# Attention of 16 heads on one core: products of 32-row head groups, fp32 probabilities times zero-padded V in four column strips

### Which function is being tuned?

```python
def attention(q, k, v, mask, Wq, bq, Wk, bk, Wv, bv, Wo, bo):   # B=32, T=S=128, DIM=128, 16 heads of 8
    qh, kh, vh = proj(q, Wq, bq), proj(k, Wk, bk), proj(v, Wv, bv)
    score = einsum('bhtd,bhsd->bhts', qh, kh) / sqrt(8)
    score = where(mask[:, None] == 0, -60000.0, score)
    attn = softmax(score, axis=-1)
    out = einsum('bhts,bhsd->bhtd', attn, vh)
    return out.transpose(0, 2, 1, 3).reshape(B, -1, 128) @ Wo.T + bo

x = x + attention(layernorm(x), ctx, ctx, mask, ...)
h = layernorm(x)
rw = route(h)                        # 8 of 64 experts for a token, weights sum to 2.5
x = x + sum_e rw[e] * mlp_e(h) + mlp_shared(h)
```

### What does the change do?

Heads are spread over the partitions so that each group of 32 rows holds four heads of eight rows, one for each of the four products `j` of a batch, and each score product uses 32 rows (`group`); the selectors zero what doesn't belong, and the copies of Q by head are gone. Probabilities stay in fp32 in four buffers. V is held in fp32 in blocks of 32 columns with eight of them filled and the others zero, and beside it stands a tile of ones in the same pattern. A batch is then multiplied with V and with the ones in 32 fp32 products with 32 output partitions each (a column strip), which give the heads already transposed and, beside them, the sums. ScalarE copies both from PSUM, VectorE inverts the sums, and GpSimd multiplies. The transposes of the output are gone; the columns of `wv`, the rows of `wo` and `bv` are put in the new order of heads.

```diff
@@ -28,7 +28,7 @@
 HQ = 4
 UH = 8
 NU = CB * NH // UH
-VW = DK + 1
+VZ = 4 * (4 * DK + DK)
 RR = NE * EI // 128
...
@@ -114,17 +113,16 @@
         k_hi, k_lo = sb("k_hi", [128, CB, T], F16), sb("k_lo", [128, CB, T], F16)
 
 
-        q_st = sb("q_st", [128, 2, HQ, 4, T], F16)
-        q_all = sb("q_all", [128, 4 * T], F16)
+        q_st = sb("q_st", [128, 2, 4, T], F16)
         k_st = sb("k_st", [128, 2, 4, T], F16)
         v_st = sb("v_st", [128, CB, D], F32)
-        v_s = sb("v_s", [128, CB, NH, 2, VW], F16)
+
+
+        v_z, ones_z = sb("v_z", [128, CB, HQ, VZ], F32), sb("ones_z", [128, VZ], F32)
         negmax = sb("negmax", [128, 128], BF16)
         max_rows = sb("max_rows", [128, T], BF16)
-        p_s = sb("p_s", [128, 2, UH * T], F32)
-        p_hi, p_lo = sb("p_hi", [128, 2, UH * T], F16), sb("p_lo", [128, 2, UH * T], F16)
-        rsum = sb("rsum", [128, NH], F32)
-        o_n = sb("o_n", [128, NH, DK], F32)
+        p_s = sb("p_s", [128, 4, UH * T], F32)
+        o_raw = sb("o_raw", [128, 2, T], F32)
...
@@ -310,11 +303,10 @@
 
             g.memset(ones_b[:, :], 1.0).then_inc(s_prep, 1)
             g.memset(negmax[:, :], 0.0).then_inc(s_prep, 1)
-            g.memset(v_s[:, :, :, 0, :], 1.0).then_inc(s_prep, 1)
-            g.memset(v_s[:, :, :, 1, :], 0.0).then_inc(s_prep, 1)
             g.memset(row_sel[:, :, :], 1.0).then_inc(s_pc, 1)
             g.memset(minus_half[:, :], -0.5).then_inc(s_pc, 1)
-            pool.wait_ge(s_pc, 2)
+            g.memset(ones_z[:, :], 0.0).then_inc(s_pc, 1)
+            pool.wait_ge(s_pc, 3)
 
             def deviation(c):
                 pool.wait_ge(s_var, c + 1)
...
@@ -327,6 +319,8 @@
             g.tensor_copy(ident_h[:, :], ident).then_inc(s_prep, 1)
             for h in range(HQ):
                 g.tensor_scalar(row_sel[:, h, :], row_sel[:, h, :], amask[:, h:h + 1], None, ALU.mult).then_inc(s_prep, 1)
+            g.memset(ones_z[:, :].rearrange("p (j w) -> p j w", j=HQ)[:, :, 0:DK], 1.0).then_inc(s_prep, 1)
+            g.memset(v_z[:, :, :, :], 0.0).then_inc(s_prep, 1)
 
...
@@ -340,25 +334,15 @@
                 g.tensor_tensor(x2[:, bass.ds(c * CT, CT)].rearrange("p (b d) -> p b d", b=CB), x_in[:, :, :], bo_b,
                                 ALU.add).then_inc(s_xb, 1)
 
-            def v_bias(c, staged):
+            def v_spread(c, staged):
+
                 wait(pool, s_b6, staged)
-                g.tensor_tensor(v_st[:, :, :], v_st[:, :, :], bv_s[:, :].unsqueeze(1).to_broadcast([128, CB, D]),
-                                ALU.add).then_inc(s_vb, 1)
-
-            def v_low(c):
-                wait(pool, s_vb, c + 1)
-                wait(pool, s_vh, c + 1)
-                g.tensor_tensor(v_s[:, :, :, 1, 0:DK], v_st[:, :, :].rearrange("p b (h e) -> p b h e", h=NH),
-                                v_s[:, :, :, 0, 0:DK], ALU.subtract).then_inc(s_v, 1)
-
-            def probs_low(c, u):
-
-                n = NU * c + u
-                wait(pool, s_ph, n + 1)
-                wait(pool, s_pv, n - 1)
-                half = slice(CT, 2 * CT)
-                g.tensor_tensor(p_lo[:, u % 2, half], p_s[:, u % 2, half], p_hi[:, u % 2, half],
-                                ALU.subtract).then_inc(s_plp, 1)
+                wait(pool, s_pv, CB * c)
+                for b in range(CB):
+                    ins = g.tensor_tensor(v_z[:, b, :, :].rearrange("p g (j w) -> p g j w", j=HQ)[:, :, :, 0:DK],
+                                          v_st[:, b, :].rearrange("p (g j e) -> p g j e", g=HQ, j=4),
+                                          bv_s[:, :].rearrange("p (g j e) -> p g j e", g=HQ, j=4), ALU.add)
+                ins.then_inc(s_v, 1)
 
             def low_part(c, low, high, full, ready, signal, picked):
...
@@ -381,6 +365,11 @@
                 pool.wait_ge(s_var2, c + 1)
                 wait(pool, s_xn2, c)
                 g.tensor_tensor(rstd2[:, :], var2[:, :], minus_half[:, :], ALU.pow).then_inc(s_rs2, 1)
+
+            def norm_heads(c, b):
+                wait(pool, s_or, CB * c + b + 1)
+                wait(pool, s_wo, c)
+                g.tensor_tensor(o_t[:, b, :], o_raw[:, 0, :], o_raw[:, 1, :], ALU.mult).then_inc(s_on, 1)
 
...
@@ -506,48 +497,24 @@
             def stack_q(c, b, place=MAIN):
                 n = CB * c + b
                 wait(act, s_qs, n + 1)
-                wait(act, s_qsa, n)
-                wait(act, s_qsv, n)
-                a.activation(q_all[:, :], place[0], ACT.Copy).then_inc(place[1], 1)
-
-            def separate_q(c, b, done):
-
-                n = CB * c + b
                 wait(act, s_sts, 2 * n - 2)
-                wait(act, s_b6, done)
-                for h in range(QA):
-                    ins = a.activation(q_st[:, b % 2, h, :, :].rearrange("p j t -> p (j t)"), q_all[:, :], ACT.Copy,
-                                       scale=qmask[:, h:h + 1])
-                ins.then_inc(s_qsa, 1)
+                a.activation(q_st[:, b % 2, :, :].rearrange("p j t -> p (j t)"), place[0], ACT.Copy).then_inc(place[1], 1)
 
             def high_weights(c, u):
                 piece = NU * (c - 1) + u
                 act.wait_ge(s_w[u % WB], 16 * ((c - 1) * (NU // WB) + (u // WB + 1)))
                 a.activation(w_hi[:, bass.ds(piece * PC, PC)], w_in[:, u % WB, :], ACT.Copy).then_inc(s_whi, 1)
 
-            def high_v(c):
-                act.wait_ge(s_vb, c + 1)
-                wait(act, s_pv, NU * c)
-                a.activation(v_s[:, :, :, 0, 0:DK], v_st[:, :, :].rearrange("p b (h e) -> p b h e", h=NH),
-                             ACT.Copy).then_inc(s_vh, 1)
+            def copy_heads(c, b):
+                wait(act, s_pv, CB * c + b + 1)
+                wait(act, s_on, CB * c + b)
+                a.activation(o_raw[:, :, :].rearrange("p k t -> p (k t)"), bank(7)[:, T:3 * T], ACT.Copy).then_inc(s_oc, 1)
 
             def exp(c, u):
                 n = NU * c + u
                 wait(act, s_st, n + 1)
-                wait(act, s_plv, n - 1)
-                wait(act, s_plp, n - 1)
-                a.activation(p_s[:, u % 2, :], bank(2 + 2 * (u % 2), 2), ACT.Exp, scale=DK ** -0.5).then_inc(s_exp, 1)
-
-            def high_probs(c, u):
-                n = NU * c + u
-                act.wait_ge(s_exp, n + 1)
-                wait(act, s_pv, n - 1)
-                a.activation(p_hi[:, u % 2, :], p_s[:, u % 2, :], ACT.Copy).then_inc(s_ph, 1)
-
-            def copy_ot(c, b, place=MAIN):
-                wait(act, s_ot, CB * c + b + 1)
-                wait(act, s_wo, c)
-                a.activation(o_t[:, b, :], place[0][:, 0:T], ACT.Copy).then_inc(place[1], 1)
+                wait(act, s_pv, CB * c + u // 2 - 1)
+                a.activation(p_s[:, u % 4, :], bank(2 + 2 * (u % 2), 2), ACT.Exp, scale=DK ** -0.5).then_inc(s_exp, 1)
...
@@ -754,16 +706,6 @@
                 wait(dve, s_xt, c)
                 normalise(xn, lambda b: x_in[:, b, :], mv, rstd, s_xn)
 
-            def separate_q(c, b, done):
-
-                n = CB * c + b
-                wait(dve, s_sts, 2 * n - 2)
-                wait(dve, s_b6, done)
-                for h in range(QA, HQ):
-                    ins = v.tensor_scalar(q_st[:, b % 2, h, :, :].rearrange("p j t -> p (j t)"), q_all[:, :],
-                                          qmask[:, h:h + 1], None, ALU.mult)
-                ins.then_inc(s_qsv, 1)
-
             def row_max(c, u):
                 n = NU * c + u
                 half = u % 2
@@ -780,20 +722,9 @@
                 wait(dve, s_st, n - 1)
                 v.tensor_copy(max_rows[p0:p0 + 64, :], bank(7)[p0:p0 + 64, 0:T]).then_inc(s_rows, 1)
 
-            def probs_low(c, u):
-                n = NU * c + u
-                wait(dve, s_ph, n + 1)
-                wait(dve, s_pv, n - 1)
-                v.tensor_tensor(p_lo[:, u % 2, 0:CT], p_s[:, u % 2, 0:CT], p_hi[:, u % 2, 0:CT],
-                                ALU.subtract).then_inc(s_plv, 1)
-
-            def norm_heads(c, b):
-                wait(dve, s_pv, NU * c + 2 * b + 2)
-                wait(dve, s_ot, CB * c + b)
-                o = bank(7)[:, 256:256 + NH * VW].rearrange("p (h e) -> p h e", e=VW)
-                link(v.reciprocal(rsum[:, :], o[:, :, DK]))
-                v.tensor_tensor(o_n[:, :, :], o[:, :, 0:DK], rsum[:, :].unsqueeze(2).to_broadcast([128, NH, DK]),
-                                ALU.mult).then_inc(s_on, 1)
+            def invert_sums(c, b):
+                wait(dve, s_oc, CB * c + b + 1)
+                v.reciprocal(o_raw[:, 1, :], o_raw[:, 1, :]).then_inc(s_or, 1)
 
             def x2_chunk(c):
...
@@ -1068,21 +982,26 @@
                 wait(pe, place[1], done)
                 select(place[0], b, (q_hi, q_lo), q_sel, s_qs)
 
-            def scores(c, u):
+            def group(p, b, i, j):
+
+                h = 2 * p + i
+                return (q_st[32 * h:32 * h + 32, b % 2, j, :], k_st[32 * h:32 * h + 32, b % 2, j, :],
+                        slice(j * T, (j + 1) * T))
+
```

(166 more changed lines are left out.)

20 lines of the change are left out of this document (2 added, 18 removed), and 7 rows, old and new, of the table USES.

### Where does the old version spend its time?

How to read it: one execution, slowest core, us unless ns; L and a number is a source line. 1 busy time by engine, 2 the same in 40 slices (tenths; PEclk the granted TensorE clock), 3 DMA queues, 4 the chain that set the end, 5 groups by cost and what they waited for, 6 DMA issues and landing times.

```text
span 1230.7 us, 28054 instructions
## 1 busy us (share of the span) xinstructions
PE 1134.6 (92%) x7600; PEld 563.9 (46%) x7600; DVE 878.3 (71%) x1680; ACT 686.7 (56%) x1149; POOL 659.7 (54%) x592
## 2 busy tenths in 40 slices
PE   5988887878878899999999999999999999999998
PEld 3555554545545434444444444444444444444443
DVE  3699999889998697666666666666666666666665
ACT  4766666666665545555555555555555555555554
POOL 5476565655653345555555555555555555555554
PEclk8998988889888799999999999999999999999999
DMA  4011111111100000000000000000000000000000
GB/s 158 19 52 29 53 45 48 51 33 47 46 6 2 1 1 0 0 1 0 0 9 0 0 9 0 0 9 0 0 0 9 0 0 9 0 0 9 0 0 17
DMA packets 25705, 20.29 MB, mean 16 GB/s; under 512 B 2000, under 2 KB 25424, under 8 KB 25552
## 3 DMA queue, kind: packets, MB, share of 16 engines
q1 hardware_dynamic: 25680, 19.97, 5.6%
HBM read 17.86 MB, written 2.10 MB: 16 GB/s over the span
## 4 chain that ended last, share of the span: by engine, by line
PE 68%; DVE 20%; issue 7%; POOL 2%; ACT 1%; DVEq 1%; ACTq 0%; POOLq 0%
PE ps L1266 19%; PE ps L1267 19%; PE ps L1268 19%; PE ps L1281 6%; DVE negmax L773 4%; DVE q_st L763 2%; DVE p_lo L787 1%; DVE xn L743 1%; DVE score L822 1%; PE ps L1081 1%; POOL p_lo L360 1%; PE ps L1145 1%; PE ps L1055 1%; DVE cmp_a L848 1%; PE ps L1085 1%
## 5 line engine op out<-in xcount | busy, mean ns | idle before, releaser
L441 POOL TENSOR_TENSOR q_st<-q_st 128x512 f16<-128x512 f32 x368 | 426.8, 1160 | 387.3 <-ACT q_st L666 370.2
L661 ACT ACTIVATE p_s<-ps 128x512 f32<-128x512 f32 x368 | 220.0, 598 | 381.1 <-PE ps L1268 380.7
L953 DVE TENSOR_TENSOR p_s<-p_s,ps 128x512 f32<-128x512 f32 x368 | 252.9, 687 | 223.7 <-PE ps L1268 152.9
L962 DVE TENSOR_TENSOR q_st<-p_s,ps 128x512 f32<-128x512 f32 x352 | 241.9, 687 | 60.2 <-DVE p_s L953 39.7
L1266 PE MATMUL ps<-x2t_hi,w_hi 128*128 (+1 forms) x736 | 280.5, 381 | 1.9 <-ACT rwt L576 1.2
L1267 PE MATMUL ps<-x2t_lo,w_hi 128*128 (+1 forms) x736 | 280.0, 380 | 0.0
L1268 PE MATMUL ps<-x2t_hi,w_lo 128*128 (+1 forms) x736 | 279.8, 380 | 0.0
L666 ACT ACTIVATE q_st<-q_st 128x512 f16<-128x512 f32 x368 | 228.9, 622 | 10.6 <-DVE q_st L962 8.6
L360 POOL TENSOR_TENSOR p_lo<-p_s,p_hi 128x512 f16<-128x512 f32 x64 | 80.5, 1257 | 133.0 <-ACT p_hi L545 132.8
L1266 PE MATMUL ps<-q_st,w_hi 128*128 128x512 f16 x368 | 139.6, 379 | 7.2 <-POOL q_st L441 6.4
L1268 PE MATMUL ps<-q_st,w_lo 128*128 128x512 f16 x368 | 139.5, 379 | 0.0
(11 more groups left out here) (139 smaller groups left out, 1507.0 us busy)
## 6 DMA issues: line engine op xcount, KB each, us to landing
w_in<-w_all_dram SPq DMA_DIRECT2D x48, 184.0 KB, 2.4
x_in<-x_dram SPq DMA_DIRECT2D x8, 256.0 KB, 3.1
c_in<-ctx_dram SPq DMA_DIRECT2D x8, 256.0 KB, 3.6
m_in<-mask_dram SPq DMA_DIRECT2D x8, 256.0 KB, 2.8
out_dram<-xn SPq DMA_DIRECT2D x8, 256.0 KB, 2.3
onehot_s<-onehot_dram SPq DMA_DIRECT2D x1, 1408.0 KB, 7.5
sel_s<-sel_dram SPq DMA_DIRECT2D x1, 512.0 KB, 4.6
cst<-consts_dram SPq DMA_DIRECT2D x1, 100.0 KB, 3.3
```

Source lines behind the costliest of these rows:

```text
L441: g.tensor_tensor(h_lo[:, k % 2, :], h_f[:, k % 2, :], h_hi[:, k % 2, :], ALU.subtract).then_inc(s_hl, 1)
L661: a.activation(sg[:, k % 2, :], bank(k % 2), ACT.Silu).then_inc(s_sg, 1)
L953: v.tensor_tensor(gu[:, k % 2, :], sg[:, k % 2, :], bank(2 + k % 2), ALU.mult).then_inc(s_gup, 1)
L962: v.tensor_tensor(h_f[:, k % 2, :], gu[:, k % 2, :], bank(4 + k % 2), ALU.mult).then_inc(s_h, 1)
```

### How long did it take before?

| | before |
|---|---|
| median of 3 runs | 1233.2 us (1232.65 to 1234.9) |
| span of the profiled execution | 1230.7 us |
| busy TensorE / VectorE / ScalarE / GpSimd | 1134.6 / 878.3 / 686.7 / 659.7 us |
| expert stage, 500 to 1231 us | TensorE busy 723.00 of 731 us, granted clock 1.00 |
| attention stage, 190 to 250 us | TensorE 48.59, VectorE 55.85, ScalarE 38.88, GpSimd 36.18 of 60 us; clock 0.90 |

### Did it help?

Slower: a run takes 6.4% more time than it did.

| | before | after |
|---|---|---|
| median | 1232.9 us (4 runs, 1232.0 to 1234.9) | 1312.2 us (4 runs, 1311.4 to 1312.5) |
| ratio | | 1.0639, 95% interval 1.0624 to 1.0654 |
| span of the profiled execution | 1230.7 us | 1310.4 us |
| busy TensorE / VectorE / ScalarE / GpSimd | 1134.6 / 878.3 / 686.7 / 659.7 us | 1178.2 / 781.6 / 600.5 / 575.0 us |
| first product with the routing weights (the expert stage) starts at | 416.29 us | 495.78 us |

The change is 6.4% slower. The expert stage starts 79.5 us later, and the span is 79.7 us longer, so all of the loss is in the attention stage. An inner chunk now takes 62.9 us where it took 50.7 (means of five). The first fence has the busy time of each engine in one of them, the lines that answer to the earlier trace rows.

What follows compares the result with a forecast made beforehand. VectorE was taken to bound the attention stage, with TensorE the bound after the change. 1233.2 us - 53 (seven and a half chunks, 7 us each) + 6 (head) = 1186 us, between 1163 and 1222.

Steps and rivals of the forecast that it cites:

- VectorE's work falls to about 35 us per chunk: Attention stage: dropping subtractions (7.6 us), Q copies (6.2) and normalisations (about 2), adding reciprocals (3.5), takes VectorE from 47.38 to about 35 us.
- The products with V cost 2.2 us per batch if four column strips run side by side: TensorE, attention stage: 32 fp32 products per batch in four overlapping strips take 8 x 0.275 us, 9 to 10 us per chunk.
- The score products with 32 rows save about 3 us per chunk: TensorE, attention stage: score products with 32 rows should overlap in pairs, saving about 3 us per chunk.
- TensorE stays near 42 us per chunk: Attention stage: 4.9 us of old V products vanish, scores save about 3, new products add 9 to 10; TensorE becomes the bound.
- With 2 us of waits the chunk takes 44 us: Inner attention chunk: TensorE's 42 us plus 2 us of waits, 7 less than before, -53 us over seven and a half chunks.
- The head pays back 6 us: Head: GpSimd zeroes 10240 fp32 elements of the new V tile, 10 us, less about 4 us of waits; net +6 us.
- If the strips don't overlap, 1360 us: Strongest slower case: V products cost 35 us per chunk, TensorE needs 67, kernel about 1360 us; chance of slower 0.13.

### Why was the prediction wrong: it summed busy time and left out the chain between the queues?

The main cause of the measured 79 us is a wait: VectorE's in-order queue stands for 19 us per chunk at the reciprocal of the sums, until TensorE has made the products with V and the mask and maxima, and ScalarE the exponents and the copy. The row maxima of the next unit stand behind it, and TensorE waits for them; so does a step of GpSimd, and through it TensorE's product with wo. TensorE's clock falls in these waits. With the reciprocal made free of that wait, and GpSimd's multiplication free of the reciprocal, with the same number and size of instructions, the kernel took 1208.1 us instead of 1312.2, and so 0.9796 (0.9764 to 0.9828) of the kernel before. TensorE's wait for the row maxima went from 32.9 to 3.9 us in five chunks, that for GpSimd from 17.1 to 4.0, and the clock from 0.76 to 0.94.

- **VectorE's work falls to about 35 us per chunk.** Right: 32.96 us were measured. A reciprocal of 128 x 128 took 0.95 us, against 0.9 forecast.
- **The products with V cost 2.2 us per batch if four column strips run side by side.** Right at full clock: 1.95 us. A product takes 0.061 us where one with 128 columns of weights takes 0.275. With the clock falls, the four batches of one chunk (from 177.8 us on) took 11.8 us, against 9 to 10 forecast. The Trainium skill, "TensorE: Matmul & The Clock Gate", in its Part 3 on packing small matmuls, says that small products which each address their own tile of the array can run concurrently. The trace agrees: 32 of them one after another would be 8.8 us (an estimate, 32 x 0.275).
- **The score products with 32 rows save about 3 us per chunk.** Nearly right: a group of eight took 0.33 us from its start to that of the next step, and there are two groups per unit. The two that they replace took 0.52 and 0.46 us. That is 0.32 us per unit and 2.6 us per chunk, all at full clock.
- **TensorE stays near 42 us per chunk.** Right for the work, wrong for the time. With TensorE's waits filled with other products its own work took 38 us per chunk at a clock of 0.99. In the changed kernel the same work took 48.0 us at a clock of 0.76. Before the change TensorE was busy for 41.5 us at 0.90. The forecast held the clock as it was without saying so.
- **With 2 us of waits the chunk takes 44 us.** This is the step that failed. TensorE stood for 14.9 us per chunk (314.6 us less 240.15 us busy, over five). Before it stood for 9.2 us. Of the 12.2 us that a chunk lost, 5.7 are more standstill and 6.6 are more busy time. The work itself is about the same (39.3 us at a clock of 0.94 with the free reciprocal, against 41.5 at 0.90 before), so the 6.6 us are put down to the clock. I took the busiest engine and added a small wait, as if TensorE's wait for row maxima would go with VectorE's load. It didn't: 30.5 us in five chunks ahead of the maxima, against 26.7 before. The wait for GpSimd ahead of the product with wo came on top, 3.4 us per chunk. The diff told what I left out: it puts a copy on ScalarE behind the exponents, a reciprocal on VectorE behind the copy, and the products with V on TensorE ahead of the mask. Together they close a loop from TensorE through ScalarE and VectorE back to TensorE, from one unit to the next.
- **The head pays back 6 us.** Wrong, of little weight. I read the new V tile as 10240 elements per partition; it is 2560, and the zeroing took 2.23 us. The first key scores start at 18.84 us, where they started at 20.30.
- **If the strips don't overlap, 1360 us.** The outcome was on this side, but not by this way.

The parts of the loop were also taken out one at a time. The reciprocals of three of the four batches put one unit later, with every value still computed: 1264.1 us. The products with V put behind mask and maxima: 1254.9 us. GpSimd's multiplication of the last batch put ahead of its mask work, so that TensorE's product with wo doesn't wait 3.4 us: 1282.5 us. These gains of 48, 57 and 30 us come to 135 us, more than the whole loss of 79, so they aren't shares of it; each shortens waits and gives back clock, and no two of them were measured together. The second gain is only in part VectorE's wait: TensorE's wait for the row maxima fell by 1.1 us per chunk, its short waits around the products with V by 3.5. The clock itself was tested by repeating a harmless mask product 36 times per chunk in TensorE's waits: the kernel got 41 us faster, 1271.2 us, and the clock went from 0.76 to 0.99. "TensorE: Matmul & The Clock Gate" of the Trainium skill says in its Part 1 that the default state is throttled and that activity releases the throttle. The trace agrees: the clock fell to 0.50 in a standstill of 3.4 us from 224.0 us on and was back at full at about 238 us.

A wait for the exponents isn't slow in itself. Put into the kernel before, ahead of its division, it left the time at 1232.4 us, because there the exponents are ready when VectorE gets to it.

Not tried was ScalarE's copy ahead of its exponents, though in the timeline the products with V are done at 219.84 us and the copy starts at 221.67. Not measured either is the time with all three parts mended at once, so whether the changed kernel with its full computation can be faster than the kernel before stays open; the 1208.1 us are of a kernel that leaves the inversion out.

### What carries over to other kernels?

Before summing busy time, write down for each new step which queue it stands in, what it waits for, and what stands behind it: a step that takes load off the bounding engine but makes it wait for a late result holds up all that follows. Here VectorE lost 30% of its work and the chunk got 24% longer. Where TensorE stands still, look at the granted clock of the stretch after, since that can cost more than the wait; a place one unit later in the queue, behind work that doesn't depend on the late result, is the first thing to try: here it gave 48 us of 1312.

### What did the hardware show beyond the forecast?

- Adding 36 products per chunk made the kernel 41 us faster, as the waits that they fill no longer lower the clock: 0.99 against 0.76.
- After the standstill the clock took longer to come back than in the kernel before. There the stretches from 213 to 219 us were at 0.50, here those from 226 to 238 us. The runs don't tell why. The kernel before, in the same view of stretches of 2 us:

```profile
211.00:213.00 2.00, 0.53 (x12) 0.36 (x13) 2.00 (x4) 0.62 (x1) 1.26 (x2) 0.89 0.17 36
213.00:215.00 2.00, 1.67 (x34) 1.58 (x33) 1.97 (x8) 1.04 (x2) 0.00 (x0) 0.50 0.54 152
...
219.00:221.00 2.00, 2.00 (x21) 1.26 (x19) 1.07 (x1) 1.19 (x2) 2.00 (x3) 0.91 0.00 0
```

- Some small VectorE operations got long while GpSimd worked. Among the routing steps behind the reciprocal of unit 4, a maximum of 128 x 64 elements took 1.07 us (223.41 us on) and a minimum 0.92 us, while GpSimd ran subtractions of two tiles at 223.24 and 224.36 us. The same two took 0.23 and 0.22 us in the kernel before; but there an addition of 128 x 32 elements took 1.09 us (241.29 us on) beside a subtraction on GpSimd, and in the changed kernel 0.21. So this isn't new with the change. It can lengthen the loop by 1.5 us per chunk, an estimate from these rows, and was not tested by itself.
